# Decoder layer on one core: the convolution's taps moved from TensorE to VectorE, a third place for decays, half of each row scatter moved into the attention

### What is the reference?

```python
xr = x @ W_in;  xs, res = xr[..., :256], xr[..., 256:]
xc = causal_depthwise_conv(xs, conv_w, taps=4) + conv_b      # each channel by itself
u  = silu(xc);  x_dbl = u @ W_x
delta = softplus(x_dbl[..., :64] @ W_dt + b_dt);  Bm, Cm = x_dbl[..., 64:80], x_dbl[..., 80:96]
hs = scan(h = exp(delta * A) * h + delta * Bm * u)           # 256 channels x 16 states
y  = (hs * Cm).sum(states) + u * D
x  = layernorm(x + (y * silu(res)) @ W_out)
x  = layernorm(x + attention(q from x, k and v from ctx, causal, 16 heads))
x  = layernorm(x + sum over the token's 2 experts of gate_e * (silu(x @ w1_e.T) * (x @ w3_e.T)) @ w2_e.T)
```

### What does the change do?

- The convolution becomes one projection per half with `w_in` unscaled (one matmul instead of four), a ScalarE copy to `u` that scales by the last tap, and three VectorE operations that add the shifted, scaled projection from PSUM to `u`. The bank can be reused when these three are done, and SiLU waits for them.
- The taps come as one column per channel and tap (128 x 8) and not as a broadcast of 512 KB; `w_conv` and the padding go.
- `decays` has three places, and each `decay` is issued one unit earlier.
- Of the eight scatters of a group, four stay in the state stage and four move behind it, among GpSimd's work of the attention stage.
- TensorE's third `y_add` moves one unit later, behind `x1_t`; ScalarE does `own_k` after the last copy of the projection and `x1_in`.

```diff
-        w_conv = sb("w_conv", [P, KCONV, DIN])
+        taps = sb("taps", [P, 2, KCONV])
-        decays = sb("decays", [P, 2, 2 * T])
+        decays = sb("decays", [P, 3, 2 * T])
...
# GpSimd
-                    if m >= 2 and k < 2 * S:
+                    if m >= 2 and k < S:
                         scatter(m - 2, (k,))
                     times_c(m, k)
...
                     diagonals(e, 0)
+                if m >= 2:
+                    scatter(m - 2, (S,))
+                if e is not None:
                     diagonals(e, 1)
+                if m >= 2:
+                    scatter(m - 2, (S + 1,))
                 add_q(m, 1)
+                if m >= 2:
+                    scatter(m - 2, (S + 2,))
                 add_bo(m)
+                if m >= 2:
+                    scatter(m - 2, (S + 3,))
...
# ScalarE
-                A(u[:, c % 2, h, :], bank[6], ACT.Copy).then_inc(s["conv_sb"], 1)
+                A(u[:, c % 2, h, :], bank[b], ACT.Copy, scale=taps[:, h, KCONV - 1:KCONV]).then_inc(s["conv_sb"], 1)
...
-                at(act, "h_sb", NU * m + k - 1)
+                at(act, "h_sb", NU * m + max(k - 2, 0))
...
-                    if k + 1 < NU:
-                        decay(m, k + 1, range(NQ))
+                    if k + 2 < NU:
+                        decay(m, k + 2, range(NQ))
...
-                        if k == 8:
+                        if k == 6:
                             conv_out(c, 0)
-                        if k == 11:
+                        if k == 9:
                             conv_out(c, 1)
-                        if k == 13:
+                        if k == 12:
                             res_out(c, 0)
...
# VectorE
+            def taps_in(c, h, b, ks):
+                at(dve, "conv_sb", 2 * c + h + 1)
+                for k in ks:
+                    d = KCONV - 1 - k
+                    at(dve, "taps_sb", 6 * c + 3 * h + d - 1)
+                    o = u[:, c % 2, h, :].rearrange("p (s t) -> p s t", s=S)[:, :, d:]
+                    v_.scalar_tensor_tensor(o, bank[b].rearrange("p (s t) -> p s t", s=S)[:, :, 0:L - d], taps[:, h, k:k + 1], o,
+                                            ALU.mult, ALU.add).then_inc(s["taps_sb"], 1)
...
+                    if c is not None and k == 7:
+                        taps_in(c, 0, 6, (2, 1, 0))
+                    if c is not None and k == 9:
+                        taps_in(c, 1, 6, (2, 1))
                     if k == 10:
                         gated(g, 0)
+                        if c is not None:
+                            taps_in(c, 1, 6, (0,))
...
# TensorE
-                for k in ks:
-                    last = MM(bank[b].rearrange("p (s t) -> p s t", s=S), w_conv[:, k, h * P:(h + 1) * P], xT[:, :, k:k + L],
-                              start=(k == 0), stop=(k == KCONV - 1))
+                if h and c >= 2:
+                    at(pe, "taps_sb", 6 * c + 3)
+                MM(bank[b], w_in[:, h * P:(h + 1) * P], xT[:, :, :].rearrange("p s t -> p (s t)"), start=True, stop=True).then_inc(s["conv_ps"], 1)
...
-                    if k in (9, 13):
-                        y_add(m, k // 4 - 1)
+                    if k == 9:
+                        y_add(m, 1)
+                    if k == 14:
+                        x1_t(g, 0)
+                        y_add(m, 2)
...
-                        if k in (6, 7):
-                            conv(c, 0, ((0, 1), (2, 3))[k - 6], 6)
-                        if k in (8, 9, 10):
-                            conv(c, 1, ((0,), (1,), (2, 3))[k - 8], 6)
-                        if k in (12, 13):
-                            res(c, k - 12, 6)
+                        if k == 5:
+                            conv(c, 0, 6)
+                        if k == 8:
+                            conv(c, 1, 6)
+                        if k in (11, 13):
+                            res(c, (k - 11) // 2, 6)
```

More of the change, by code:

```diff
@@ L95, in build @@
         delta_rep = in_w3.rearrange("p (b t) -> p b t", b=NB)
-        conv_taps = in_w3[:, 3 * T:5 * T].rearrange("p (k c) -> p k c", k=KCONV)
         rotk = sb("rotk", [P, 2, T])
@@ L101, in build @@
         xn = [sb(f"xn{i}", [P, S, D])[:, :, :] for i in range(3)]
-        xT = sb("xT", [P, S, KCONV - 1 + L])
+        xT = sb("xT", [P, S, L])
         u = sb("u", [P, 2, 2, T])
@@ L220, in build @@
         names = """passed w_load w_later w13_load w2_load pool_const dve_const act_const
-        x_load0 x_load1 x_load2 ctx_load mask_load xT_ps xT_sb conv_ps conv_sb res_ps res_sb u_sb sres_sb sres_direct
+        x_load0 x_load1 x_load2 ctx_load mask_load xT_ps xT_sb conv_ps conv_sb taps_sb res_ps res_sb u_sb sres_sb sres_direct
         dtl_ps dtl_sb z_ps z_sb zexp_sb softp delta_sb du_sb delta_set c_sb btok_ps btok_sb duT_ps duT_sb bdiag_sb
@@ L246, in build @@
         load(w_in[:, :], a["W_in"])
-        load(conv_taps, a["conv_w"].partition_broadcast(P))
+        load(taps[:, :, :], a["conv_w"])
         load(conv_b[:, :], a["conv_b"])
@@ L453, in _ @@
             link(g_.memset(zrow[:, D + 1:D + 2], -1.0))
-            link(g_.memset(xT[:, :, :], 0.0))
             link(g_.memset(eps_col[:, :], EPS))
@@ L578, in _ @@
             act.wait_ge(s["w_load"], 16 * NW)
-            act.wait_ge(s["pool_const"], 20)
+            act.wait_ge(s["pool_const"], 19)
             A(a_neg[:, :, :], a_log[:, :, :], ACT.Exp).then_inc(s["act_const"], 1)
@@ L583, in x_in, with u_silu @@
                 at(act, "xT_ps", c + 1)
[L584 to L588, removed]
+                A(xT[:, :, :], bank[b].rearrange("p (s t) -> p s t", s=S), ACT.Copy).then_inc(s["xT_sb"], 1)
+            def u_silu(c, h):
+                at(act, "taps_sb", 6 * c + 3 * h + 3)
+                A(u[:, c % 2, h, :], u[:, c % 2, h, :], ACT.Silu, bias=conv_b[:, h:h + 1]).then_inc(s["u_sb"], 1)
             def sres_direct(c, h, b):
@@ L592, in sres_direct, with conv_out @@
                 A(sres[:, c, h, :], bank[b], ACT.Silu).then_inc(s["sres_direct"], 1)
-            def conv_out(c, h):
+            def conv_out(c, h, b=6):
                 at(act, "conv_ps", 2 * c + h + 1)
-                A(u[:, c % 2, h, :], bank[6], ACT.Copy).then_inc(s["conv_sb"], 1)
+                A(u[:, c % 2, h, :], bank[b], ACT.Copy, scale=taps[:, h, KCONV - 1:KCONV]).then_inc(s["conv_sb"], 1)
             def res_out(c, h):
@@ L603, in silus @@
                 nc.scalar.preload_act_table_set("silu_and_others")
-                at(act, "conv_sb", 2 * (c - 2) + 2)
                 for h in range(2):
-                    A(u[:, c % 2, h, :], u[:, c % 2, h, :], ACT.Silu, bias=conv_b[:, h:h + 1]).then_inc(s["u_sb"], 1)
+                    u_silu(c, h)
                 at(act, "res_sb", 2 * (c - 2) + 2)
@@ L652, in decay @@
                 at(act, f"delta_load{r}", 64 * m + 64)
-                at(act, "h_sb", NU * m + k - 1)
+                at(act, "h_sb", NU * m + max(k - 2, 0))
                 for q in qs:
-                    last = A(by_state(decays[:, k % 2, :])[:, :, q, :], delta_rep[:, b, toks[r]].rearrange("p (i t) -> p i t", i=2), ACT.Exp,
+                    last = A(by_state(decays[:, k % 3, :])[:, :, q, :], delta_rep[:, b, toks[r]].rearrange("p (i t) -> p i t", i=2), ACT.Exp,
                              scale=a_neg[:, q, b:b + 1])
@@ L725, in _ @@
             x_in(0, 3)
+            conv_out(0, 0, 0)
+            conv_out(0, 1, 1)
             nc.scalar.preload_act_table_set("silu_and_others")
-            u_direct(0, 0, 0)
-            u_direct(0, 1, 1)
+            u_silu(0, 0)
+            u_silu(0, 1)
             sres_direct(0, 0, 2)
@@ L740, in _ @@
             btok_out(0, 0)
+            conv_out(1, 0, 7)
+            conv_out(1, 1, 6)
             nc.scalar.preload_act_table_set("silu_and_others")
-            u_direct(1, 0, 7)
-            u_direct(1, 1, 6)
+            u_silu(1, 0)
+            u_silu(1, 1)
             sres_direct(1, 0, 2)
@@ L748, in _ @@
             duT_out(0, 1, 7)
-            act.wait_ge(s["dve_const"], 8)
+            act.wait_ge(s["dve_const"], 7)
             decay(0, 0, range(NQ))
             decay(0, 1, range(NQ))
+            decay(0, 2, range(NQ))
             for m in range(G):
@@ L791, in _ @@
                         ln_scale1(g, 0)
-                own_k(g, 0)
-                own_k(g, 1)
                 if c is not None:
                     res_out(c, 1)
-                own_k(g, 2)
                 x1_in(g, 0)
-                own_k(g, 3)
+                for j in range(4):
+                    own_k(g, j)
                 if e is not None:
@@ L826, in _ @@
                     decay(e, 1, range(2, NQ))
+                    decay(e, 2, range(NQ))
                 else:
@@ L894, in _ @@
             early(dve, "gate_sb y_sb y_sb")
-            dve.wait_ge(s["pool_const"], 20)
+            dve.wait_ge(s["pool_const"], 19)
             v_.tensor_copy(identb[:, :], ident[:, :]).then_inc(s["dve_const"], 1)
@@ L902, in _ @@
```

(40 more changed lines are left out.)

### What does the profiler show before the change?

One profiled execution on the slowest core, in us unless ns is written; L12 is line 12 of the kernel. 1 busy time (PEld: TensorE's weight loads), 2 busy tenths in 40 slices (PEclk: granted clock), 3 DMA queues, 4 the chain that ended last, 5 costly groups with the idle time before them and its releaser, 6 DMA issues.

```text
span 1037.0 us, 29540 instructions
## 1 busy us (share of the span) xinstructions
PE 905.6 (87%) x10235; PEld 579.7 (56%) x10236; DVE 711.7 (69%) x1456; ACT 725.6 (70%) x2225; POOL 581.8 (56%) x387
## 2 busy tenths in 40 slices
PE   6699899999899798989989977986955999999997
PEld 2344554554355355435534543543435999999982
DVE  1487688787678777767867767797654666666647
ACT  3587997886798698679858865964733555555556
POOL 2598268459729945972894497288033334444420
PEclk9899999999999999999999988998976999999999
DMA  4526105200700430070043006002132111111144
GB/s 122 114 52 144 32 3 115 60 11 14 164 12 21 93 84 11 15 163 12 21 97 71 11 15 143 2 20 100 67 111 60 47 48 48 46 48 47 47 120 154
DMA packets 68475, 66.63 MB, mean 64 GB/s; under 512 B 8912, under 2 KB 62352, under 8 KB 67984
## 3 DMA queue, kind: packets, MB, share of 16 engines
q1 hardware_dynamic: 63440, 55.58, 21.7%
q0 software_dynamic: 4352, 8.99, 2.6%
q10 hardware_dynamic: 576, 0.62, 0.2%
HBM read 49.03 MB, written 16.13 MB: 63 GB/s over the span
## 4 chain that ended last, share of the span: by engine, by line
PE 45%; issue 20%; POOL 13%; ACT 10%; DVE 10%; DMA 2%; SPq 0%; POOLq 0%; DVEq 0%; ACTq 0%
PE pair_a L1702 6%; PE pair_b L1706 6%; ACT prob L696 6%; POOL xg L530 4%; POOL prob L498 4%; PE y_ps L1422 3%; PE bank L1714 3%; PE y_ps L1714 3%; PE pair_b L1502 3%; PE y_ps L1502 2%; PE bank L1513 2%; POOL hst L498 2%; DVE prob L934 2%; PE pair_a L1534 2%; PE bank L1326 1%
## 5 line engine op out<-in xcount | busy, mean ns | idle before, releaser
L655 ACT ACTIVATE decays<-w,a_neg 128x256 f32<-128x256 f32 x512 | 220.9, 511 | 48.8 <-DVE prob L934 27.1
L498 POOL TENSOR_TENSOR hst<-hst,c_rep 128x1024 f32<-128x1024 f32 x64 | 151.4, 2372 | 16.5 <-DVE hst L934 15.7
L569 POOL DMA_INDIRECT y<-aoT,dest x72 | 81.3, 1129 | 132.2 <-DVE aoT L1248 128.6
L498 POOL TENSOR_TENSOR prob<-prob,c_rep 128x1024 f32<-128x1024 f32 x56 | 132.4, 2369 | 6.6 <-DVE prob L934 5.7
L530 POOL DMA_INDIRECT xg<-x_all,pos x64 | 65.6, 1025 | 92.0 <-DVE pos L1084 80.8
L934 DVE TENSOR_TENSOR_SCAN prob<-decays,pair_b 128x1024 f32<-128x1024 f32 x32 | 73.1, 2285 | 46.8 <-issue 27.6
L1422 PE MATMUL y_ps<-hst,sum 128*32 128x256 f32 x512 | 71.6, 429 | 30.4 <-POOL prob L498 30.4
L696 ACT ACTIVATE prob<-pair_b,nmax 128x128 f32<-128x128 f32 x256 | 90.4, 401 | 5.0 <-DVE nmax L992 5.0
L696 ACT ACTIVATE prob<-y_ps,nmax 128x128 f32<-128x128 f32 x256 | 90.8, 415 | 0.0
L490 POOL TENSOR_TENSOR w<-diag,b_tok 128x1024 f32<-128x1024 f32 x32 | 61.7, 1959 | 46.7 <-DVE prob L939 23.3
L1702 PE MATMUL pair_a<-qk,u 128*128 128x128 f32 x592 | 79.1, 277 | 0.0
(11 more groups left out here) (287 smaller groups left out, 2154.2 us busy)
## 6 DMA issues: line engine op xcount, KB each, us to landing
w<-d_dram SPq DMA_DIRECT2D x64, 256.0 KB, 7.0
c_rep<-c_dram SPq DMA_DIRECT2D x64, 128.0 KB, 4.0
qk<-xg SPq DMA_DIRECT2D x79, 65.0 KB
d_dram<-zpos SPq DMA_DIRECT2D x8, 512.0 KB, 3.2
xn<-in_x SPq DMA_DIRECT2D x8, 256.0 KB, 3.1
cn<-in_ctx SPq DMA_DIRECT2D x8, 256.0 KB, 3.4
mask_b<-in_mask SPq DMA_DIRECT2D x8, 256.0 KB, 3.2
w<-in_w1T SPq DMA_DIRECT2D x1, 2048.0 KB, 7.6
```

The source lines that it names most:

```text
L498: g_.tensor_tensor(by_state(ring(k)), by_state(ring(k)), c_rep[:, :, toks[r]].rearrange("p q (i t) -> p i q t", i=2), ALU.mult).then_inc(s ...
L569: pool.indirect_dma_start(y2[:, :], bass.IndirectOffsetOnAxis(ap=dest[:, b:b + 1], axis=0), ys[:, b % 4, :], None).then_inc(s[f"y_out{b % ...
L655: last = A(by_state(decays[:, k % 2, :])[:, :, q, :], delta_rep[:, b, toks[r]].rearrange("p (i t) -> p i t", i=2), ACT.Exp, scale=a_neg[:, ...
```

### How fast was the old version?

| quantity | value |
|---|---|
| time, median of 3 runs | 1041.16 us (1039.62 to 1041.73) |
| profiled execution: its own time, its span | 1038.75 us, 1037.0 us |
| TensorE matmul busy | 905.6 us, 87% of the span |
| VectorE busy | 711.7 us, 69% |
| ScalarE busy | 725.6 us, 70% |
| GpSimd busy | 581.8 us, 56% |
| TensorE's granted clock, mean | 0.962 |

### What was predicted before the run?

GpSimd was taken to pace the state stage of scattering groups. Four groups at 3.3 us, two at 4.8, two at 1 and the start at 1 made 26 us less: 1015 us, 8 times in 10 between 1001 and 1032.

### Did it help?

Run time went down by 3.2%.

The kernel after takes 1007.15 us (median of four runs, 1005.75 to 1008.23) against 1040.47 us before: ratio 0.9678, 95% interval 0.9661 to 0.9695, 33.3 us less.

A forecast was written before the change was run, and what follows sets the result against it.

The forecast's parts named there:

- GpSimd sets the pace of the stage, through TensorE's wait ahead of the third sum: State stage of scattering groups: GpSimd busy 41.34 of 42.90 us; TensorE waits 5.2 us per group for its twelfth product.
- the price of a scatter: GpSimd, state stage: 1.02 us plus issue waiting, about 1.2 us each; 4.8 us per group, about 29 us in six.
- The moved scatters are free where they went: Scatters move to GpSimd's room: 5.2 us per group ahead of the query sum, 9.5 us ahead of the mask.
- VectorE's taps would eat 1 to 2 us of the gain in each of the four groups that have both: VectorE, state stage: six operations, 4.1 us per group, with about 3 us idle left, cost about 1 to 2 us.
- The first two groups would gain 1 us each, the start 1 us: First two groups: TensorE's relief outweighs VectorE's load, perhaps 1 us each; start: load and weight product go, perhaps 1 us less.
- The third place for decays and the later third sum take couplings away: State stage: the extra decay place and the third sum's later position remove couplings; no size given.
- The rival in which VectorE's scans are the real pace: State stage: GpSimd only follows VectorE's scans; 4.1 us in six groups are added, 1066 us; chance of slower 0.10.
- the term for the taps: VectorE's new convolution operations: about 1 to 2 us off the gain in each of four groups, leaving 3.3 us each.

### Why was the prediction right, and what it mis-sized?

**The main cause: four of each group's eight indirect DMAs no longer stand among GpSimd's products in the state stage.** With this edit alone in the kernel before the time was 1011.12 us against 1040.64 us (ratio 0.9722), and with all eight scatters put back into the state stage of the kernel after it was 1039.01 us. Of 33.3 us, 29.5 are this edit; all the other edits together, without it, gave 1.6 us (ratio 0.9985).

**GpSimd sets the pace of the stage, through TensorE's wait ahead of the third sum.** Right in kind, with a wait read too long. The prediction put this wait at 5.2 us per group; its row adds up the waits ahead of two sums, 1.7 to 1.8 us ahead of the second and 2.5 us ahead of the third, and the 5.2 us in it was a single wait, of the seventh group. Before, TensorE stood still for 2.5 us until the twelfth product was there, and in the fifth group VectorE's last scan came 4.9 us late; with the scatters split the wait is gone and the last scan comes 0.6 us late. The prediction had put the price of a scatter at 1.2 us from its 1.02 us and the issue around it, 4.8 us per group and 29 us in six groups. Measured: 4.9 us per group, 29.5 us. That this fits so well is in part luck, for a term was left out: part of the loss was TensorE's clock. In the fifth group the granted clock behind the gap was 0.56 and the third sum took 3.6 us, against 1.9 us at full clock. In the fourth group the clock stayed at 1.00 behind the same gap, and the split alone gave that group 3.8 us, and the third, fifth and sixth 5.4 to 5.5 us.

**The moved scatters are free where they went.** Right but for 0.6 us. GpSimd's wait ahead of the query sum shrank from 5.2 to 3.2 us per group and that ahead of the mask from 9.5 to 7.1 us; with the edit alone the attention stage of the fifth group took 37.5 us where it had taken 36.9, while its state stage, from its first scan to the end of its last, took 48.7 us where it had taken 54.8.

**VectorE's taps would eat 1 to 2 us of the gain in each of the four groups that have both.** This step failed: no such cost appeared. Its parts were near: a tap operation was put at 0.69 us and took 0.74, so 4.4 us per group; the convolution's matmuls were to fall by 6.1 us per group and fell by 5.9 (8.1 to 2.2); and the taps did delay the last scan, by 0.9 us. But the periods of the third to sixth groups are 86.0, 86.4, 86.2 and 86.1 us in the kernel after, and 86.1, 86.1, 86.3 and 86.1 us with the split alone and the old convolution. Two things were wrong. The room on VectorE was read from a window of the stage that ended ahead of the last scan and of the 3.2 us of idle time before it: the prediction counted on 3 us left, and with the split alone VectorE was idle for 6.8 us of the stage. And the prediction ended the path at the last scan, while the attention stage begins when TensorE has the queries. With the split scatters, the later sum, ScalarE's new order and the old convolution, VectorE waited 1.3 us for the queries behind its last scan, and the first scores came 50.8 us after the group's first scan; with the new convolution the queries were there, and the scores came after 50.3 us. So next to that kernel (1010.00 us) the new convolution with its placement gives about 0.5 us per group, 2.9 us in all, where 4 to 8 us of loss had been set down. Whether that is TensorE's relief itself is open. In the kernel with the old convolution TensorE also waited 1.3 us per group between two projections set in neighbouring units, for ScalarE's copy of the first; the new schedule sets them two units apart and has no such wait, and no run changed this alone.

**The first two groups would gain 1 us each, the start 1 us.** Mis-sized: these groups gained 0.4 and 0.0 us, and the first scan of all began at 49.0 us against 48.9. In the traces the new convolution with its placement is worth some 0.5 us per group there too, and the later sum with ScalarE's new order costs 0.8 and 0.5 us (periods of 82.8 and 86.0 us with the old convolution and both of these, against 82.0 and 85.5 us with the split scatters alone).

**The third place for decays and the later third sum take couplings away.** Wrong as written. The third place is worth nothing (1007.37 us without it). The later sum is a loss of 14.0 us by itself (1054.64 us) and of 18.5 us with the split scatters (1029.61 us), because ScalarE's program then holds the last copy of the projection behind head copies that wait for that sum, and TensorE's transposes wait for the bank. With ScalarE's new order (1010.00 us) it is no longer a loss: next to the split alone it costs 0.5 to 0.8 us in each of the first six groups and gives 2.0 us in the seventh, which has no convolution (period 84.36 against 86.35 us). The prediction put no price on this reordering.

**The rival in which VectorE's scans are the real pace, 1066 us,** is refuted by the split alone: with VectorE's work unchanged the fifth group's stage became 6 us shorter. After the change VectorE is close to that role, busy 39.6 us of the 43.3 us from the third scan to the last.

The sum came to 26 us in place of 33 mostly through the term for the taps: 3.3 us were forecast for each of the third to sixth groups, and 5.0 were measured in the mean (5.6, 3.4, 5.6, 5.4). The seventh and eighth groups gave 6.7 and 5.8 us where 4.8 were forecast, and the first two groups and the start 0.3 us where 3 were.

### What carries over to other kernels?

Work that no one waits for, such as these DMA issues on GpSimd, should not stand between operations that another engine waits for; its price is its own time and issue gaps, and in some of the groups here also a slower clock on the waiting engine afterwards; it is nearly free in a stage where its engine waits anyway (0.6 us here against 6.1). Before an engine's idle time is counted as room for new work, look up what ended it, and take the window to the end of the stage. Then follow the path past the last instruction of the busy engine to the first one of the next stage: here the one came 0.9 us later with the taps and the other still 0.5 us earlier. Moving one instruction in one engine's program can need a second engine's order to move with it, and the trace of the edit alone shows which.

### What was not expected of the hardware?

- With all eight scatters back in the kernel after, a sum on VectorE of two SBUF tiles took 2.96 us and not 0.43 us while GpSimd multiplied two SBUF tiles beside it, and ended 0.3 us behind GpSimd's product. In the kernel after the taps, with one input in PSUM, took 0.72 to 0.75 us in all 48 cases, also where they ran beside a product of GpSimd, and the scans, with decays in SBUF and entries in PSUM, stayed at 2.25 to 2.29 us.
- A gap of 2.55 us on TensorE was followed by a stretch of 3.9 us with a mean granted clock of 0.56, and one of 3.4 us by one of 6 us at 0.50: what ran in the second of these stretches took nearly twice its time (the fourth sum 3.3 us for 1.9). A gap of 2.54 us a group earlier was followed by 3.9 us at 1.00. It was read from the traces of the kernel before and of the kernel after with all scatters back, not tried by itself.
